# A fused two-layer graph network on eight cores: the head is rearranged, and TensorE forms the last graph's residual and its centred transpose

## The chip, the cores and the metric

The kernel runs on all 8 cores of one Trainium2 chip. Each core works on 4 of the 32 graphs and exchanges nothing with the others. The metric is the device time of the slowest core in microseconds (us), the median over runs.

## What is computed

Per graph x is 256 nodes by 128 features and adj is a 256 by 256 mask. Layer 0 is a convolution branch and a message branch joined by a GRU gate, layer 1 an attention over the graph. Cut to what matters here:

```python
h  = relu(layernorm(x))
c  = relu(bn2(conv17(relu(bn1(conv1(h.T))))) + h.T).T
s  = h @ w_se.T + b_se                              # 3 columns
A  = exp(-(squared distances of the rows of s))     # mask is adj
n  = A @ relu(h @ w_msg.T + b_msg)
gi, gh = [c, n] @ w_ih.T + b_ih, h @ w_hh.T + b_hh
r, z = sigmoid(gi_r + gh_r), sigmoid(gi_z + gh_z)
x1 = x + (1 - z) * tanh(gi_n + r * gh_n) + z * h
h  = relu(layernorm(x1))
Xp = h @ W_a;  S = Xp @ Xp.T;  m = norm of each row of S
att = softmax(where(adj > 0, leaky(S / (m * m.T)), masked), axis=2)
out = x1 + elu(att @ h + bias)
```

## The kernel before

The kernel is written engine by engine: each engine has a fixed list of calls, and semaphores alone tie the lists together. An engine does its list in order, so a call that waits holds back all that stands behind it on its engine. The graphs are b = 0 to 3 of a core; two neighbouring graphs are a pair k, and the convolution and the distance stage work by pairs. A graph has NT = 2 tiles t of 128 nodes. Names in the trace drop the graph's number (`xn`, `gru`, `edge`), and all of PSUM is one tensor `bank` with 8 banks that tables at the top hand out.

**Head.** SyncE issues x of graph 0, then `mids` (message and attention weights), the 17 convolution taps in four loads (`raw`), x of graphs 2 and 3, adjacency and gate weights (`g_w`). ScalarE's queue issues x of graph 1 (L526), `smalls` (batch-norm vectors and the conv1 weights, L527) and `bias_rows` (L528). VectorE takes the moments of graph 0 and 1 (`moments1`, L641 and L645), splits the bias rows into a rounded part and a rest (`split_bias`, L658 and L661, which waits for `bias_rows`), and then normalizes (`xn1_`, L651). GpSimd computes 1/sqrt(var) by a power (`rstd1_`, L366 and L369) and the five steps of `norm_consts` (L385 to L393). TensorE multiplies the identity by itself 13 times (`warm`, L968), transposes `xn` of graph 0 (`hT_`, L973), warms twice more, and goes on to graph 1, `conv1` (L979) and `messages` (L986, L989).

**Middle.** The 17-tap convolution of a pair is split into sums and differences of even and odd taps in three products of rounded parts (`conv2_common`, `conv2_odd`, `conv2_even`, all L1020); between them stand distances, messages and the gate products (`gate_...`, L962 to L964). `gate_z_c(3)` is the last gate product of the last graph.

**Tail of a graph.** ScalarE forms z (`update`, L496), VectorE `candidate` (L732), ScalarE tanh (L501), VectorE `keep_` (L742), `state_share` (L736, z times h) and `new_state` (L276, their sum in `gru`). TensorE transposes it (`gruT_`, L1101), VectorE adds x (`residual1`, L747), takes the moments (`moments2`, L753 and L757), GpSimd makes `rstd` (L373, L375), VectorE normalizes (`xn2_`, L763; `h2b_`, L770), TensorE transposes (`h2T_`, L1107), ScalarE applies the relu (`h2_cols`), TensorE projects (`xp`, L1112), ScalarE copies (`xp_cols`), TensorE makes the scores (L1116). ScalarE takes row norms (L507) and the leaky part (L512), GpSimd the inverse root (L379), TensorE spreads it over the rows (`imag_row_`, L1122), VectorE scales (`scaled`, L777) and masks (`masked`, L784), ScalarE exponentiates (`prob_`, L517), TensorE transposes (L1129), a copy brings it back (`probT_cols`), TensorE multiplies (`pv`, L1137), and ScalarE's `u_exp_` (L523) with VectorE's `u_neg_`, `elu_`, `result` (L794, L798, L293) make the output, which SyncE stores.

## Time and profile before

| what | us |
|---|---|
| median of 3 runs (lowest, highest) | 78.83 (78.22, 79.81) |
| the profiled execution, its own time | 79.06 |
| its span, first to last instruction, slowest core (core 1) | 77.2 |
| spans of the eight cores, shortest and longest | 74.5, 77.2 |
| busy on core 1: TensorE matmul, VectorE, ScalarE, GpSimd | 67.7, 58.8, 45.2, 15.1 |

The span is that of one profiled execution; what lies outside it (1.86 us here) is in the measured time too. A row of a timeline gives start, duration, engine, line, operation, tiles and shape, and in brackets how long the engine was idle before it and what released it. A fused row (x4) starts with its first instruction.

### The profile page before, as it was taken

The numbers are of one execution on the slowest core, as the hardware profiler recorded it, in microseconds if no ns is written. First come the engines' busy times: TensorE is split into PE (matmuls) and PEld (weight loads), VectorE is DVE, ScalarE is ACT, GpSimd is POOL, SyncE is SP. The second block draws the span as 40 slices with busy tenths as digits, with TensorE's granted clock in tenths as the row PEclk, the third lists the DMA queues.
The fourth block names the chain that finished last, engine by engine and source line by source line (L and its number), as shares of the span: only waits on it lengthen the run. The fifth ranks groups of instructions, "written<-read, shape, count | busy, mean of one in ns | idle before, by whom it ended". The sixth has DMA issues, their size and how long they took to land.

```text
span 77.2 us, 1598 instructions; the slowest of 8 cores (74.5 to 77.2 us)
## 1 busy us (share of the span) xinstructions
PE 67.7 (88%) x458; PEld 60.2 (78%) x458; DVE 58.8 (76%) x216; ACT 45.2 (59%) x129; POOL 15.1 (20%) x55
## 2 busy tenths in 40 slices
PE   2993499999999999999999999999999798879900
PEld 2992475999988789999998899999966378669700
DVE  3152980999999679945389299699899898999980
ACT  0600148990479951824388733056589799999810
POOL 5468500033500000000000006004007543210000
PEclk9999758999999999999999999999999999999999
DMA  0957999996000000000000000000000000000052
GB/s 1 257 82 222 329 332 306 314 298 239 19 0 0 0 0 0 4 8 0 0 0 0 0 0 8 0 0 0 0 0 4 0 0 0 0 0 8 30 173 69
DMA packets 2892, 5.22 MB, mean 68 GB/s; under 512 B 322, under 2 KB 1732, under 8 KB 2884
## 3 DMA queue, kind: packets, MB, share of 16 engines
q1 hardware_dynamic: 2592, 4.92, 21.8%
q10 hardware_dynamic: 292, 0.20, 0.9%
q14 instruction: 4, 0.03, 0.4%
q8 instruction: 4, 0.07, 0.4%
HBM read 4.60 MB, written 0.52 MB: 66 GB/s over the span
## 4 chain that ended last, share of the span: by engine, by line
PE 71%; ACT 11%; DMA 7%; DVE 4%; issue 2%; ACTq 1%; DVEq 0%
PE bank L1020 25%; DMA bias_rows<-bias_dram 7%; PE bank L964 6%; PE bank L963 6%; PE bank L962 5%; PE bank L1013 4%; ACT edge L517 3%; PE bank L989 3%; PE bank L1112 3%; PE bank L979 3%; PE bank L1116 3%; ACT xn L523 3%; PE bank L1005 2%; PE bank L973 2%; ACT adjT L507 2%
## 5 line engine op out<-in xcount | busy, mean ns | idle before, releaser
L373 POOL TENSOR_TENSOR var<-mv,eps 128x2 f32<-128x2 f32 x4 | 1.3, 328 | 35.7 <-DVE mv L757 35.7
L968 PE MATMUL bank<-ident 128*128 128x128 f32 x34 | 6.8, 368 | 1.5 <-POOL ident L407 1.5
L968 PEld LDWEIGHTS bank<-ident 128*128 128x128 f32 x34 | 6.3, 280 | 1.5 <-POOL ident L407 1.5
L211 ACT ACTIVATE hT<-bank 128x256 f32<-128x256 f32 x4 | 1.5, 382 | 9.2 <-PE bank L973 9.2
L1020 PE MATMUL bank<-cv_hi,c_wl 128*128 128x256 f32 x34 | 5.5, 295 | 0.0
L1020 PE MATMUL bank<-cv_hi,c_wh 128*128 128x256 f32 x34 | 5.4, 290 | 0.0
L1020 PE MATMUL bank<-cv_lo,c_wh 128*128 128x256 f32 x34 | 5.2, 290 | 0.0
L1137 PE MATMUL bank<-r_t,raw 128*128 128x128 f32 x32 | 4.9, 287 | 0.1
L1020 PEld LDWEIGHTS bank<-cv_hi,c_wl 128*128 128x128 f32 x34 | 4.6, 189 | 0.3
L1020 PEld LDWEIGHTS bank<-cv_hi,c_wh 128*128 128x128 f32 x34 | 4.6, 189 | 0.1
L1137 PEld LDWEIGHTS bank<-r_t,raw 128*128 128x128 f32 x32 | 4.3, 190 | 0.5 <-ACT raw L208 0.3
L1116 PE MATMUL bank<-z_t 128*128 128x256 f32 x16 | 4.2, 386 | 0.5 <-ACT z_t L208 0.5
L1020 PEld LDWEIGHTS bank<-cv_lo,c_wh 128*128 128x128 f32 x34 | 4.4, 189 | 0.1
L473 ACT ACTIVATE n_hi<-bank 128x256 fp32r<-128x256 f32 x4 | 1.5, 385 | 4.8 <-PE bank L1013 4.8
L517 ACT ACTIVATE edge<-edge,rmin 128x256 f32<-128x256 f32 x8 | 4.1, 521 | 0.0
L1013 PE MATMUL bank<-edge,msg 128*128 128x256 f32 x16 | 4.1, 379 | 0.0
L973 PE MATMUL bank<-ident,xn 128*128 128x128 f32 x8 | 2.1, 353 | 2.3 <-DVE xn L651 2.3
L777 DVE SCALAR_TENSOR_TENSOR edge<-bank,imag,edge 128x256 f32<-128x256 f32 x8 | 3.7, 480 | 0.4 <-PE bank L1122 0.4
L1020 PE MATMUL bank<-cv_hi,c_sh 128*128 128x256 f32 x18 | 3.9, 309 | 0.0
L962 PE MATMUL bank<-h_hi,g_wh 128*128 128x256 f32 x12 | 3.8, 318 | 0.0
L258 DVE TENSOR_TENSOR edge<-edge,adjT 128x512 f32<-128x512 f32 x4 | 2.7, 681 | 1.4 <-ACT edge L469 1.4
L1116 PEld LDWEIGHTS bank<-z_t 128*128 128x128 f32 x16 | 2.7, 190 | 1.2 <-ACT z_t L208 0.9
(153 smaller groups left out, 224.9 us busy)
## 6 DMA issues: line engine op xcount, KB each, us to landing
adjT<-adj_t_dram SPq DMA_DIRECT2D x2, 512.0 KB, 9.9
adj_in<-adj_dram SPq DMA_DIRECT2D x2, 512.0 KB, 12.2
raw<-w_taps_dram SPq DMA_DIRECT2D x3, 256.0 KB, 6.7
g_w<-w_gates_dram SPq DMA_DIRECT2D x1, 576.0 KB, 10.2
out_dram<-msg SPq DMA_DIRECT2D x4, 128.0 KB, 1.7
x_in<-x_dram SPq DMA_DIRECT2D x3, 128.0 KB, 7.1
raw<-w_taps_dram SPq DMA_DIRECT2D x1, 320.0 KB, 6.4
mids<-mid_dram SPq DMA_DIRECT2D x1, 130.0 KB, 3.0
```

Source lines behind the costliest of these rows:

```text
L258: eng.tensor_tensor(edge[b][:, :, :], edge[b][:, :, :], adjT[k][:, g * NT:(g + 1) * NT, :], ALU.mult).then_inc(edge_done[b], 1)
L517: act.activation(att[b][:, t, :], att[b][:, t, :], ACT.Exp, scale=-1.0, bias=rmin[b][:, t:t + 1], accum_out=rsum[b][:, t:t + 1]).then_inc( ...
L777: dve.scalar_tensor_tensor(att[b][:, t, :], ps_cols(BANK_IMAG[b]), imag[b][:, t:t + 1], att[b][:, t, :], ALU.mult, ALU.mult).then_inc(an_d ...
L962: pe.matmul(out, w_hi, v_hi, start=start, stop=False, skip_group_check=shared)
L963: pe.matmul(out, w_hi, v_lo, start=False, stop=False, skip_group_check=shared)
L964: return pe.matmul(out, w_lo, v_hi, start=False, stop=stop, skip_group_check=shared)
L968: pe.matmul(bank[:, n, 0:P], ident[:, :], ident[:, :], start=True, stop=True)
L973: last = pe.transpose(bank[:, BANK_HT[b], t * P:(t + 1) * P], xn1[b][:, t, :], ident[:, :])
L1013: last = pe.matmul(ps_cols(BANK_NMP[b]), msg[b][:, m, :], edge[b][:, m, :], start=(m == 0), stop=(m == NT - 1))
L1020: last = pe.matmul(out, (w_lo if term == LH else w_hi)[:, m, :], (v_lo if term == HL else v_hi)[:, :, of], start=(start and n == 0), stop= ...
L1116: pe.matmul(ps_cols(BANK_SCORE[NT * b + t]), xpT[b][:, t * P:(t + 1) * P], xpT[b][:, :], start=True, stop=True).then_inc(score_mm, 1)
L1137: last = pe.matmul(bank[:, BANK_PV[NT * b + t], 0:D], probT[b][:, m, t * P:(t + 1) * P], h2b[b][:, m, :], start=(m == 0), stop=(m == NT - 1))
```

## The change

**Loads.** x of graph 0 comes in two halves of 64 partitions, one issued by SyncE and one by ScalarE, so ScalarE's queue now issues half of x0, x1 and `smalls`. The bias rows travel inside `mids` (392 columns in place of 260), and the load of `bias_rows` is gone.

**Head.** `norm_consts` leaves GpSimd: VectorE forms the batch-norm variances (`norm_vars`, which waits for `smalls`) ahead of `xn1_(0)`, their inverse roots ride in the last two columns of graph 1's `rstd1`, and VectorE finishes them after `xn1_(1)`. `split_bias` follows them. `warm` is 11 in place of 13, and the two `warm` ahead of `hT_(1)` and the two single ones near the end are gone.

**Last graph.** For graph 3 (`LATE`, `JOINT`) TensorE adds up x + 0.5 (share + keep) by products with the identity and with 0.5 times the identity, and next to it the centred transpose by products with `half_center` (0.5 I - 0.5/D), in place of `new_state`, `gruT_`, `residual1` and the transpose of the normalized rows. Relu and projection are applied to the centred values, and the deviation's inverse comes in afterwards, spread over the rows by TensorE and multiplied in by VectorE. ScalarE copies x1 out and forms the positive part of the result.

**Order.** The lists of VectorE, ScalarE, GpSimd and TensorE are written anew from `conv2` to the end, with new bank tables. Some roundings change engine: the first half of the even taps, `h_rounded(0)` and `(3)`, `c_rounded(0)` and `(3)`, `d_hi(1)` go to VectorE; `messages_out(0)` and `(1)`, `sums_rounded(1)`, `gate_rounded(1)` and `probT_cols(1, 0)` to ScalarE; `xp_cols(3)` to VectorE.

```diff
-            load_x(0)
+            sp.dma_start(x_in[0][0:64, :, :], x[0][0:64]).then_inc(x_loaded[0], 16)
             sp.dma_start(mids[:, :], mid).then_inc(mid_loaded, 16)
...
+            act.dma_start(x_in[0][64:128, :, :], x[0][64:128]).then_inc(x_loaded[0], 16)
             act.dma_start(x_in[1][:, :, :], x[1]).then_inc(x_loaded[1], 16)
             act.dma_start(smalls[:, :], small).then_inc(small_loaded, 16)
-            act.dma_start(bias_rows[0:Q + 1:Q, :], bias_in.broadcast_to([2, SE_EVEN])).then_inc(bias_loaded, 16)
...
+                if b == NORMS_WITH:
+                    pool.wait_ge(bn_step, 1)
+                width = NT + 2 if b == NORMS_WITH else NT
+                pool.tensor_tensor(rstd1[b][:, 0:width], var1[b][:, 0:width], half[:, 0:width],
+                                   ALU.pow).then_inc(rstd1_done, 1)
...
+            def norm_vars():
+                dve.wait_ge(small_loaded, 16)
+                dve.tensor_scalar(var1[NORMS_WITH][:, NT:NT + 2], norm["v"], 1.0, BN_EPS,
+                                  ALU.mult, ALU.add).then_inc(bn_step, 1)
...
+            def x1_cols(b):
+                act.wait_ge(stat2_done, b + 1)
+                act.activation(x1[b][:, :, :], ps_rows(BANK_GRU[b]), ACT.Copy).then_inc(x1_cols_done, 1)
...
+            def v_pos_(b, t):
+                act.wait_ge(pv_mm, NT * b + t + 1)
+                act.wait_ge(rinv_done, NT * b + t + 1)
+                act.activation(y_out[b][:, t, :], bank[:, BANK_PV[NT * b + t], 0:D], ACT.Relu,
+                               scale=rinv[b][:, t:t + 1]).then_inc(v_pos_done, 1)
...
+            def xp_scaled(b):
+                dve.wait_ge(xp_steps[b], XP_COLS)
+                dve.wait_ge(rrow_mm, LATE.index(b) + 1)
+                dve.tensor_tensor(xpT[b][:, :], ps_cols(BANK_RROW[b]), xpT[b][:, :], ALU.mult).then_inc(xp_steps[b], 1)
...
+            def joint_result(b, t):
+                dve.wait_ge(u_neg_done, NT * b + t + 1)
+                dve.wait_ge(v_pos_done, NT * JOINT.index(b) + t + 1)
+                dve.scalar_tensor_tensor(y_out[b][:, t, :], elu[b][:, t, :], -1.0, y_out[b][:, t, :],
+                                         ALU.add, ALU.add).then_inc(y_done[b], 1)
...
+            def x1_base(b):
+                pe.wait_ge(x_loaded[b], X_PARTS[b] * 16)
+                for t in range(NT):
+                    pe.matmul(ps_rows(BANK_GRU[b])[:, t, :], ident[:, :], x_in[b][:, t, :], start=(t == 0), stop=False,
+                              skip_group_check=True)
...
+            def x1_keep(b):
+                pe.wait_ge(keep_done, b + 1)
+                for t in range(NT):
+                    last = pe.matmul(ps_rows(BANK_GRU[b])[:, t, :], nn[b][:, t * P:(t + 1) * P], half_ident[:, :],
+                                     start=False, stop=True, skip_group_check=True)
+                last.then_inc(gruT_mm, 1)
...
+            def centered_keep(b):
+                pe.wait_ge(keep_done, b + 1)
+                pe.matmul(ps_cols(BANK_H2T[b]), half_center[:, :], nn[b][:, :], start=False, stop=True,
+                          skip_group_check=True).then_inc(xp_steps[b], 1)
+
+            def row_scale(b):
+                pe.wait_ge(rstd2_done, b + 1)
+                for t in range(NT):
+                    last = pe.transpose(bank[:, BANK_RROW[b], t * P:(t + 1) * P],
+                                        rstd2[b][:, t:t + 1].broadcast_to([P, P]), ident[:, :])
+                last.then_inc(rrow_mm, 1)
...
-            warm(13, 0)
+            warm(11, 0)
             hT_(0)
-            warm(2, 1)
+            pe.wait_ge(hT_done[0], 1)
             hT_(1)
```

Three places of the lists follow. Here a name keeps its graph's number as its last digit (`xn10` is `xn1` of graph 0, `x13` is `x1` of graph 3). First VectorE at the start of the program, before:

```order
L641 BN_STATS stat11<-x_in1 128x6 x2
L645 BN_AGGR mv11<-stat11 128x2 x2
L658 CAST bias_parts<-bias_rows 1x132 x2
L661 TENSOR_TENSOR bias_parts<-bias_rows,bias_parts 1x132
L651 TENSOR_SCALAR xn10<-x_in0,mv10,rstd10 128x128 x2
L651 TENSOR_SCALAR xn11<-x_in1,mv11,rstd11 128x128 x2
L668 COPY c2_s<-raw 128x128
```

and now:

```order
L663 BN_STATS stat11<-x_in1 128x6 x2
L667 BN_AGGR mv11<-stat11 128x2 x2
L681 TENSOR_SCALAR var11<-smalls 128x2
L673 TENSOR_SCALAR xn10<-x_in0,mv10,rstd10 128x128 x2
L673 TENSOR_SCALAR xn11<-x_in1,mv11,rstd11 128x128 x2
L686 TENSOR_TENSOR bn_s<-rstd11,smalls 128x2
L688 TENSOR_TENSOR bn_m<-bn_s,smalls 128x2
L690 TENSOR_TENSOR bn_b<-smalls,bn_m 128x2
L694 CAST bias_parts<-mids 33x132
L696 TENSOR_TENSOR bias_parts<-mids,bias_parts 1x132
```

The reader of `bias_rows` ahead of the normalization is gone; a reader of `smalls` stands there, and the bias follows behind.

Second VectorE around `candidate(3)` (it writes `r_t3` from `bank`), before:

```order
L726 SCALAR_TENSOR_TENSOR r_t3<-r_t3,hn3 128x256
L747 SCALAR_TENSOR_TENSOR x12<-bank,x_in2 128x256
L732 TENSOR_TENSOR r_t3<-bank,r_t3 128x256
L753 BN_STATS stat22<-x12 128x6 x2
L757 BN_AGGR mv22<-stat22 128x2 x2
L736 SCALAR_TENSOR_TENSOR gru3<-z_t3,hT3 128x256
L742 SCALAR_TENSOR_TENSOR nn3<-z_t3,nn3 128x256
L276 TENSOR_TENSOR gru3<-gru3,nn3 128x256
L763 TENSOR_SCALAR hn2<-x12,mv22,rstd22 128x128 x2
L747 SCALAR_TENSOR_TENSOR x13<-bank,x_in3 128x256
```

and now:

```order
L761 SCALAR_TENSOR_TENSOR r_t3<-r_t3,hn3 128x256
L835 SCALAR_TENSOR_TENSOR edge0<-bank,imag0,edge0 128x256
L782 SCALAR_TENSOR_TENSOR x12<-bank,x_in2 128x256
L803 BN_STATS stat22<-x12 128x6 x2
L809 BN_AGGR mv22<-stat22 128x2 x2
L842 ISA edge0,rmin0<-edge0,adj_in0 128x256
L842 ISA rmin0 128x1
L767 TENSOR_TENSOR r_t3<-bank,r_t3 128x256
L771 SCALAR_TENSOR_TENSOR gru3<-z_t3,hT3 128x256
L816 TENSOR_SCALAR hn2<-x12,mv22,rstd22 128x128 x2
L777 SCALAR_TENSOR_TENSOR nn3<-z_t3,nn3 128x256
```

The first scaling and masking of graph 0 and the moments of graph 2 now stand ahead of `candidate(3)`, and the sum and the residual of graph 3 have left VectorE.

Third TensorE behind the last gate product, before:

```order
L1101 MATMUL bank<-ident,gru2 128x128 x2
L1107 MATMUL bank<-ident,hn1 128x128 x2
L1112 MATMUL bank<-c20,mids 128x256
L1112 MATMUL bank<-c21,mids 128x256
L1116 MATMUL bank<-z_t0 128x256 x2
L1116 MATMUL bank<-z_t1 128x256
L1101 MATMUL bank<-ident,gru3 128x128 x2
L1116 MATMUL bank<-z_t1 128x256
L1107 MATMUL bank<-ident,hn2 128x128 x2
```

and now:

```order
L1230 MATMUL bank<-c21,mids 128x256
L1195 MATMUL bank<-ident,xc3 128x128 x2
L1175 MATMUL bank<-x_in3,ident 128x128 x2
L1234 MATMUL bank<-z_t1 128x256 x2
L1182 MATMUL bank<-half_ident,gru3 128x128 x2
L1225 MATMUL bank<-ident,hn2 128x128 x2
L1188 MATMUL bank<-half_ident,nn3 128x128 x2
L1201 MATMUL bank<-gru3,half_center 128x256
L1230 MATMUL bank<-c22,mids 128x256
L1240 MATMUL bank<-ident,imag1 128x128 x2
L1206 MATMUL bank<-nn3,half_center 128x256
```

`gruT_(2)`, `h2T_(1)`, `xp(0)`, both `scores` of graph 0 and `imag_row_(0)` have moved ahead of the last gate product, and the new products of graph 3 stand behind it.

## Rows read from the trace of the kernel before

**Rows 1.** Waits of core 1: total us, times, longest.

```profile
DVE bias_parts L658 <- DMA bias_rows<-bias_dram: 2.3, 1, 2.3
```

**Rows 2.** Spans and mean granted TensorE clock, core by core.

```profile
core 1: 77.2 us, clock 0.976
...
core 3: 74.7 us, clock 1.000
```

**Rows 3.** Timeline of core 1, the head.

```profile
1.65 0.92 ACTq L528 DMA_DIRECT2D bias_rows<-bias_dram  x1
...
4.65 0.71 POOL L369 TENSOR_TENSOR rstd<-var,half 128x2 f32<-128x2 f32 x1
4.70 0.25 DVE L645 BATCH_NORM_AGGREGATE mv<-stat 128x2 f32<-128x6 f32 x2
...
5.27 0.65 SPq L351 DMA_DIRECT2D g_w<-w_gates_dram  x1
...
8.06 1.12 DVE L651 TENSOR_SCALAR xn<-x_in,mv,rstd 128x128 f32<-128x128 f32 x4
...
8.72 0.69 PE L973 MATMUL bank<-ident,xn 128*128 128x128 f32 x2 [2.28 <-DVE xn L651]
...
13.99 0.62 PE L1020 MATMUL bank<-cv_hi,c_sh 128*128 128x256 f32 x3
```

**Rows 4.** Timeline of core 3, the head.

```profile
4.06 0.49 DVE L641 BATCH_NORM_STATS2 stat<-x_in 128x6 f32<-128x128 f32 x2 [2.47 <-DMA x_in<-x_dram]
...
6.76 1.12 DVE L651 TENSOR_SCALAR xn<-x_in,mv,rstd 128x128 f32<-128x128 f32 x4
7.42 0.20 PEld L973 LDWEIGHTS bank<-ident,xn 128*128 128x128 f32 x2 [0.29 <-DVE xn L651]
...
11.43 0.61 PE L1020 MATMUL bank<-cv_hi,c_sh 128*128 128x256 f32 x3
```

**Rows 5.** Stretches of core 1: length, busy by engine, clock, DMA, GB/s.

```profile
9.65:12.30 2.65, 2.65 (x10) 1.72 (x9) 1.55 (x4) 1.44 (x4) 0.00 (x0) 0.54 1.07 331
14.00:56.10 42.10, 42.10 (x321) 39.74 (x320) 34.36 (x111) 24.01 (x58) 4.48 (x8) 1.00 0.12 37
...
56.75:75.00 18.25, 14.76 (x90) 11.29 (x88) 17.31 (x78) 16.05 (x62) 4.69 (x8) 1.00 0.06 20
```

**Rows 6.** Tile smalls on core 1: issue to landing.

```profile
DMA to landing us min/median/max: 3.2/3.2/3.2
```

**Rows 7.** Chain of core 1 in order of time: start, us, what.

```profile
56.36 0.22 PE bank L1107 x2
56.57 0.43 PE bank L1112 x2
...
59.51 0.43 PE bank L1116 x2
```

**Rows 8.** Timeline of core 1, the tail.

```profile
56.17 0.47 ACT L496 ACTIVATE z_t<-bank,gate_b 128x256 f32<-128x256 f32 x1 [0.58 <-PE bank L964]
...
58.08 0.42 DVE L742 SCALAR_TENSOR_TENSOR nn<-z_t,nn 128x256 f32<-128x256 f32 x1
...
60.05 0.49 DVE L753 BATCH_NORM_STATS2 stat<-x 128x6 f32<-128x128 f32 x2
...
60.57 0.25 DVE L757 BATCH_NORM_AGGREGATE mv<-stat 128x2 f32<-128x6 f32 x2
...
60.76 0.48 DVE L777 SCALAR_TENSOR_TENSOR edge<-bank,imag,edge 128x256 f32<-128x256 f32 x1
...
61.40 0.43 DVE L784 CUSTOM_DVE_ANT_0 edge<-edge,adj_in 128x256 f32<-128x256 f32 x1
...
65.42 1.03 PE L1116 MATMUL bank<-z_t 128*128 128x256 f32 x4
...
73.96 0.61 DVE L798 SCALAR_TENSOR_TENSOR xn<-bank,rinv,xn 128x128 f32<-128x128 f32 x2
```

**Rows 9.** DMA issues of the page: KB each, us to landing.

```profile
g_w<-w_gates_dram SPq DMA_DIRECT2D x1, 576.0 KB, 10.2
```

More of the change, by code:

```diff
@@ L12 @@
 T = G * NT
+LATE = (3,)
+JOINT = (3,)
 C = G * N
@@ L862, in _ @@
             keep_(0)
+            state_share(0)
+            new_state(dve, 0)
+            pos_(0)
+            edge_product(dve, 2)
             d_lo(dve, 1)
+            residual1(0)
+            stats2(0)
+            state_share(1)
+            gated(1)
+            aggregates2(0)
+            candidate(1)
+            n_lo_(2)
             pos_(1)
+            keep_(1)
+            xn2_(0)
+            new_state(dve, 1)
+            hb_sum(dve, 1)
             h_rest(dve, 3)
-            state_share(0)
-            gated(1)
-            new_state(dve, 0)
-            hb_sum(dve, 1)
-            edge_product(dve, 2)
-            residual1(0)
-            candidate(1)
-            moments2(0)
-            edge_product(dve, 3)
-            keep_(1)
-            state_share(1)
-            new_state(dve, 1)
-            n_lo_(2)
-            xn2_(0)
+            residual1(1)
+            stats2(1)
+            edge_product(dve, 3)
+            h2b_(0)
+            aggregates2(1)
             conv2_cols(2)
             conv2_cols(3)
-            residual1(1)
             c_lo_(2)
-            moments2(1)
-            h2b_(0)
+            xn2_(1)
+            c_rounded(dve, 3)
+            c_lo_(3)
             n_lo_(3)
-            c_lo_(3)
             gated(2)
-            xn2_(1)
+            centered(3)
+            h2b_(1)
             candidate(2)
@@ L951, in _ @@
             result(dve, 2, 1)
+            joint_result(3, 0)
+            u_neg_(3, 1)
             result(dve, 2, 0)
-            u_neg_(3, 1)
-            elu_(3, 0)
-            elu_(3, 1)
-            result(dve, 3, 0)
-            result(dve, 3, 1)
+            joint_result(3, 1)
         @block.tensor
@@ new lines, in _ @@
+            conv2_common(1, 1, HH)
+            gate_hn(2)
+            gate_in_c(1)
+            conv2_common(1, 2, LH)
+            gate_r_n(1)
+            dist(2)
+            gate_z_c(1)
+            conv2_even(1, 0, HH)
+            conv2_common(1, 2, HH)
+            gate_r_c(1)
+            pe.wait_ge(ed_done, 3)
+            gruT_(0)
+            conv2_common(1, 0, LH)
+            nmp(2)
+            conv2_odd(1, 0, HL)
+            conv2_odd(1, 1, HL)
+            conv2_odd(1, 1, HH)
@@ L1265, in _ @@
+            gate_z_h(3)
+            imag_row_(0)
+            gruT_(2)
+            gate_in_n(3)
+            gate_in_c(3)
             gate_z_n(3)
-            gate_in_c(3)
             gate_z_c(3)
-            pe.wait_ge(r_t_done, 4)
-            gruT_(2)
-            h2T_(1)
-            xp(0)
+            pe.wait_ge(x1_done, 3)
             xp(1)
-            scores(0, 0)
+            pe.wait_ge(leaky_done, 2)
+            centered_base(3)
+            x1_base(3)
+            scores(1, 0)
@@ L1274, in _ @@
             pe.wait_ge(gw_done, 4)
-            scores(0, 1)
-            scores(1, 0)
-            pe.wait_ge(leaky_done, 1)
-            gruT_(3)
             scores(1, 1)
+            x1_share(3)
             h2T_(2)
-            pe.wait_ge(x1_done, 4)
-            imag_row_(0)
+            x1_keep(3)
+            centered_share(3)
             xp(2)
+            pe.wait_ge(leaky_done, 4)
+            imag_row_(1)
+            centered_keep(3)
+            probT_(0, 0)
             scores(2, 0)
-            pe.wait_ge(leaky_done, 4)
```

581 lines of the change are left out of this document (308 added, 273 removed).

## The prediction

> **What bounds the kernel now.** I read the waits first, then the cores, then the head's timeline, then stretches and the tail. The longest wait of an engine that others need at once is VectorE's for the bias rows, 2.3 us [rows 1]. VectorE was free at 4.95 (4.70 + 0.25) and GpSimd had graph 0's inverse deviation at 5.36 (4.65 + 0.71), yet the normalization began at 8.06 [rows 3], since `split_bias` stands ahead of it and waited until 7.2 for two rows of 132 numbers. TensorE, its warm-up over, sat idle for 2.28 us and began the transpose at 8.72. The reader is to see a second loss behind it: from 9.65 to 12.30 core 1 had a granted clock of 0.54 [rows 5], nearly all of it at the lower level, 1.2 GHz. Core 3 is the control: its bias came earlier, the normalization began at 6.76, TensorE had waited 0.29 us, and its mean clock is 1.000 [rows 2, 4]. From the normalization to the first convolution product core 1 took 5.93 us (13.99 - 8.06), core 3 took 4.67 (11.43 - 6.76); the clock cost 1.26 us. From there on nothing depends on the head but its end: span less start of normalization is 69.1 on core 1 and 67.9 on core 3, and the difference of 1.2 is the clock again. A microsecond gained at the normalization is therefore a microsecond of the span.
>
> From 14.00 to 56.10 TensorE has no idle time (42.10 of 42.10), VectorE is busy 34.36 [rows 5]. So TensorE's list bounds the middle, and what is put into it costs its full length. From `candidate(3)` at about 56.75 to the last result at 75.0 VectorE is busy 17.31 of 18.25 and ScalarE 16.05 [rows 5]: the tail is bound by VectorE, with ScalarE and the last graph's chain close behind.
>
> **The head, part by part.** The bias load goes, and with it the wait. In its place `norm_vars` waits for `smalls`. The trace does not show `smalls` as the third load of ScalarE's queue, so its landing is bounded by two rows. It took 3.2 us from an issue at 1.17 [rows 6]; half of x0 goes ahead of it, so its issue moves to about 1.65 and by this row it lands at 4.85, before VectorE is free. The other bound is what stood in that third place at that time: the bias load, issued at 1.65, landed near 7.2 [rows 1, 3]. I take the first, because it is the same transfer. The Trainium skill (DMA: Bandwidth & Descriptors, "Why a DMA increments its semaphore by 16 and not by 1") says that a copy is spread over the largest number of DMA engines, at most 16, that divides its slowest dimension on both sides. By this rule two bias rows went over two engines and 128 rows of `smalls` go over sixteen, which speaks for the first bound; were the place in the queue what counts, the forecast would be the first rival below.
>
> With `smalls` at 4.85: `norm_vars` at 4.95, about 0.2 us for a step of two columns with its hand-over, and `xn1_(0)` at 5.4, bound by GpSimd. `xn1_(1)` must wait for the second power: 5.36 plus 0.2 plus 0.71 gives 6.3, where it stood 0.6 behind the first before, so 0.3 later. The list of TensorE now waits for the relu of graph 0 ahead of `hT_(1)`, about 0.4 us, in place of two warm products of the same length; I give this 0.2. The first convolution product comes at 5.4 + 4.67 + 0.3 + 0.2 = 10.6, against 13.99. TensorE ends 11 warm products at about 5.7 and starts `hT_(0)` at 6.05, idle for 0.4, so the clock should stay at 2.4 GHz as on core 3. `norm_consts` and the bias (five small steps, under 1.5 us in all) stand behind `xn1_(1)` and are needed only by the first activations 1.5 us later: nothing. Halving x0 over two queues: nothing, as both halves were in flight with x1 anyway; bounds plus and minus 0.3. The slowest of eight cores counts: core 3's moments began at 4.06, half a microsecond behind core 1's, and I charge this, so the head gives 3.4 - 0.5 = 2.9 us.
>
> **The middle.** Ahead of the last gate product TensorE additionally does `gruT_(2)` and `h2T_(1)` (0.22 each), `xp(0)` (0.43), two scores (0.43 each) and `imag_row_(0)` (0.22) [rows 7]: 1.95 us. The gates end 42.1 + 1.95 = 44.05 after the first convolution product, and `candidate(3)` starts 0.65 later, at 44.7; before it was 56.75 - 13.99 = 42.8. The swaps of roundings between VectorE and ScalarE have cover: VectorE has 7.7 us and ScalarE 18 us of idle time in that stretch [rows 5]. Without that cover each would cost its 0.4. The same cover takes `centered(3)`, two operations of 0.3 on VectorE, and GpSimd's two new constant matrices, which that engine (4.48 busy of 42.1) makes between the two layers.
>
> **The tail.** VectorE's work from `candidate(3)` on, 17.31 us before. What moves ahead of it: scaling 0.48, masking 0.43 with 0.09 of read-out, the moments of graph 2 at 0.49 + 0.25 [rows 8], together 1.73. What goes: `new_state(3)`, `residual1(3)` and `probT_cols(1, 0)`, each a 128x256 operation of 0.42 as in [rows 8], 1.26; two `elu_` of 0.30, 0.6. What comes: `xp_cols(3)` and `xp_scaled(3)`, 0.84; the wider `u_neg_` and `joint_result`, 0.3. Sum 17.31 - 1.73 - 1.26 - 0.6 + 1.14 = 14.86; with the same idle time of 0.94 this is 15.8. VectorE ends 44.7 + 15.8 = 60.5 after the first convolution product, against 75.0 - 13.99 = 61.0: 0.5 us gained. ScalarE gains three or four operations (x1, two positive parts, a copy, less one copy, near 1.1 us) and has some 2.5 us of graph 0 moved ahead of `update(3)`; it ends no later. The last graph's chain gets shorter: from `keep_` at 58.08 to the scores at 65.42 were 7.3 us [rows 8], through sum, transpose, residual, moments, root, normalization and transpose. Now the centred projection needs none of these. But TensorE's list has 4.9 us of other products between the last gate and the end of `centered_keep(3)`, and 2.4 us more up to the scores (copies in between hidden), so they come 7.5 us behind the gates in place of 9.3. The extra 1.95 us ahead of the gates eat that. What is late next is VectorE, so I count only its 0.5.
>
> **Sum.** The profiled execution took 79.06 with a span of 77.2. 79.06 - 2.9 - 0.5 = 75.66; it lay 0.23 above the median of the runs, so about 75.5.
>
> **Rivals.**
>
> *The wait moves to `smalls`.* For it: third place in the same queue at the same time as the bias, whose landing spread over more than a microsecond between cores. Against it: its own 3.2 us. Then `xn1_(0)` starts at 7.4, TensorE idles for 2.35 us, the clock falls as on core 1, and the first convolution product comes at 7.4 + 4.67 + 1.26 + 0.2 = 13.5. The head gives 0.5, the tail 0.5: 77.8.
>
> *The middle does not follow.* The list starts three microseconds earlier, the data do not. The gate weights land at 5.27 + 10.2 = 15.5 [rows 3, 9], and ScalarE's new list has them ahead of `h_cols(2)`, with VectorE's splits behind. I see some 1.5 us of waits of TensorE there that before were covered; against it, TensorE's first eight microseconds of convolution need none of it. 75.5 + 1.5 = 77.0.
>
> *The chain was the bound.* If the idle time of VectorE in the tail was the last graph's chain, it goes, and ScalarE's moved work counts in full: 0.94 and half a microsecond more, 74.0.
>
> *Slower.* One mechanism: on VectorE `candidate(3)` stands behind the first scaling and masking of graph 0, which wait for scores, norms, root and `imag_row_(0)`. From `xp` of graph 0 at 56.57 to its scaling at 60.76 were 4.2 us [rows 7, 8]. In the new list `xp(0)` stands 5.9 us of products ahead of the end of the gates, so the scaling is ready 1.7 us early. Each microsecond beyond this slack delays the last graph's whole chain by one. To end slower than before with the head as forecast it must be late by 1.7 + 3.4 = 5.1 us; if the head fails as in the first rival, 2.7 suffice. Graph 0 three to four microseconds later than I read it, in a failed head, gives about 80.6.
>
> **How the numbers follow.** Forecast 0.54, the chain 0.12, the middle 0.14, the wait on `smalls` 0.15, slower 0.05. About 2 per cent (1.6 us) is what a measurement of this kernel can tell from no change, so faster means under 77.25: forecast and chain nearly whole (0.65) and most of the middle case (0.11), 0.76. Within 2 per cent are the case of `smalls` and the rest, 0.20, slower 0.04. The range holds forecast, chain and middle case and stops short of 77.8: 73.7 to 77.6. The unknown costs (landing of `smalls` up to 2.4 us, the halved x0 0.3) lie in it but for the worst landing.
>
> **What would show it.** The head is right if `xn1_(0)` starts between 5.3 and 6.1 on all cores, the wait for `bias_rows` has no successor above 0.5 us on VectorE, the clock is 1.00 between 6 and 14 us, and the first convolution product is near 10.6 to 11.1. The middle is right if TensorE is idle for less than 0.5 us from there to the last gate product, some 44 us later. The tail is right if VectorE is busy for 14 to 15.5 us from `candidate(3)` on, and if the scores of graph 3 come 7 to 8 us behind the gates. The prediction is wrong if VectorE waits for `smalls`, if the clock falls again, or if TensorE waits in the convolution for splits of weights.

## The result and the profile after

The changed kernel took 83.19 us in the median of 4 runs (83.1 to 83.45). The kernel before, run beside it, took 79.32 us (78.22 to 80.26). The ratio is 1.059 (95% interval 1.041 to 1.077): slower, where 75.5 us and faster were forecast. The profiled execution took 83.1 us with a span of 81.3 on core 2. The experiments ran later; beside them the kernel before took 77.4 to 78.7 us, so ratios carry over between the two, absolute times do not to better than a microsecond or two. Ratios leave out executions in which one die was over 1 per cent longer at a lower clock, or whose time was over 1.5 per cent above the fastest of the same kernel, so a median can lie above what its ratio says.

Spans and mean granted clocks, core by core, of the changed kernel:

```profile
core 2: 81.3 us, clock 0.937
core 3: 80.1 us, clock 0.994
...
core 7: 78.2 us, clock 0.978
```

Before, the slowest span was 77.2 at 0.976 [rows 2]. Seven of eight cores are now above 80. The head of core 2, its timeline (start, duration, engine and line; in brackets the idle time ahead and what ended it):

```profile
0.74 0.55 SPq L354 DMA_DIRECT2D x_in<-x_dram  x1
0.75 0.57 ACTq L547 DMA_DIRECT2D x_in<-x_dram  x1
1.34 0.57 SPq L355 DMA_DIRECT2D mids<-mid_dram  x1
1.36 0.83 ACTq L548 DMA_DIRECT2D x_in<-x_dram  x1
...
2.21 0.45 ACTq L549 DMA_DIRECT2D smalls<-small_dram  x1
...
3.67 0.49 DVE L663 BATCH_NORM_STATS2 stat<-x_in 128x6 f32<-128x128 f32 x2 [2.21 <-DMA x_in<-x_dram]
...
4.80 0.71 POOL L384 TENSOR_TENSOR rstd<-var,half 128x2 f32<-128x2 f32 x1
...
6.05 0.49 DVE L663 BATCH_NORM_STATS2 stat<-x_in 128x6 f32<-128x128 f32 x2 [1.61 <-DMA x_in<-x_dram]
...
8.79 0.17 DVE L681 TENSOR_SCALAR var<-smalls 128x2 f32<-128x2 f32 x1 [1.96 <-DMA smalls<-small_dram]
8.86 0.60 DVE L673 TENSOR_SCALAR xn<-x_in,mv,rstd 128x128 f32<-128x128 f32 x2
...
9.13 1.01 POOL L384 TENSOR_TENSOR rstd<-var,half 128x4 f32<-128x4 f32 x1 [2.03 <-DVE var L681]
...
9.52 0.44 PE L1047 MATMUL bank<-ident,xn 128*128 128x128 f32 x2 [2.92 <-DVE xn L673]
...
10.18 0.60 DVE L673 TENSOR_SCALAR xn<-x_in,mv,rstd 128x128 f32<-128x128 f32 x2 [0.71 <-POOL rstd L384]
...
11.38 1.97 PE L1053 MATMUL bank<-hT,smalls 128*128 128x256 f32 x4
...
16.37 0.99 PE L1094 MATMUL bank<-cv_hi,c_sh 128*128 128x256 f32 x3
```

This answers to the head before [rows 3]. Four things are to be seen.

1. ScalarE's queue issues half of x0 at 0.75, x of graph 1 at 1.36 and `smalls` at 2.21. I had put the issue of `smalls` at 1.65.
2. Graph 0's inverse deviation is ready at 5.51 (4.80 + 0.71), close to the 5.36 forecast. But x of graph 1 arrives only at 6.05 and `smalls` at 8.79, and both stand ahead of `xn1_(0)` on VectorE. So it starts at 8.86, 0.8 us later than before the change.
3. The second power waits for `smalls` too and is wider (1.01 us), so `xn1_(1)` is 1.3 us behind `xn1_(0)`.
4. TensorE is idle for 2.92 us, and behind that its products run at half the rate. The four passes of `conv1` then take 1.97, and the first convolution product comes at 16.37, 7.5 us behind the start of the normalization. It was 5.9 on core 1 and 4.7 on core 3 before [rows 3, 4].

Stretches of core 2 (busy time of TensorE, its weight loads, VectorE, ScalarE and GpSimd, then granted clock, DMA share, GB/s):

```profile
10.00:13.00 3.00, 2.07 (x6) 1.32 (x6) 2.54 (x11) 1.29 (x4) 0.14 (x1) 0.57 1.02 327
13.00:16.30 3.30, 3.30 (x11) 2.33 (x11) 2.32 (x8) 3.30 (x9) 0.00 (x0) 0.50 1.02 308
16.30:20.00 3.70, 3.70 (x19) 3.70 (x19) 3.41 (x12) 1.59 (x5) 2.11 (x5) 0.50 0.68 238
20.00:60.20 40.20, 40.20 (x296) 37.60 (x296) 30.84 (x101) 21.24 (x55) 4.87 (x13) 0.99 0.01 2
```

The granted clock is at the lower level (0.5 of 2.4 GHz, 1.2 GHz) until beyond 20 us. Before, it was at 0.54 in one stretch of 2.65 us [rows 5]. The low clock now reaches 4 us into the convolution, where TensorE has no idle time.

The middle and the tail of core 7, whose first product was at 15.02 and whose clock was low only ahead of it:

```profile
15.00:59.10 44.10, 44.10 (x332) 41.50 (x331) 36.84 (x120) 24.63 (x63) 6.97 (x17) 1.00 0.09 29
```

```profile
59.90:76.10 16.20, 13.88 (x92) 11.56 (x91) 15.04 (x69) 14.81 (x57) 4.01 (x6) 1.00 0.05 18
```

Three rows of its timeline, the candidate of graph 3, the scores of graph 3 and the last result:

```profile
59.91 0.42 DVE L767 TENSOR_TENSOR r_t<-bank,r_t 128x256 f32<-128x256 f32 x1
...
66.79 1.03 PE L1234 MATMUL bank<-z_t 128*128 128x256 f32 x4
...
75.31 0.28 DVE L867 SCALAR_TENSOR_TENSOR msg<-xn,msg 128x128 f32<-128x128 f32 x1
```

TensorE has no idle time from the first product to the last gate product (44.10 of 44.10). `candidate(3)` comes 44.9 us behind the first product, the scores 7.7 us behind the gates, the last result ends 60.6 behind the first product. So the middle and the tail did what was forecast of them (44.05, 44.7, 7.5 and 60.5), yet the span ends 63.2 us behind the first product (78.2 - 15.02), exactly as before (77.2 - 13.99). The whole loss lies ahead of the first product or in the low clock behind it, and a gain of 0.4 us is missing at the very end (VectorE ended 61.0 behind the first product before, and ends 60.6 behind it now).

### The profile page after: what moved, and what is told of

Read it like the earlier page. It is cut to its first block, busy times and chain, and to the rows that moved or that the text cites. A ratio compares the mean times of both kernels' runs of the same rounds, so it can differ in the third digit from the quotient of the medians.

```text
span 81.3 us, 1630 instructions; the slowest of 8 cores (78.2 to 81.3 us)
## 1 busy us (share of the span) xinstructions
PE 71.6 (88%) x464; PEld 64.3 (79%) x464; DVE 59.3 (73%) x219; ACT 45.3 (56%) x130; POOL 15.6 (19%) x54
## 4 chain that ended last, share of the span: by engine, by line
PE 74%; DMA 8%; DVE 8%; issue 3%; ACTq 2%; POOL 1%; DVEq 0%; POOLq 0%
PE bank L1094 26%; DMA smalls<-small_dram 8%; PE bank L1036 6%; PE bank L1038 5%; PE bank L1037 5%; PE bank L1063 4%; PE bank L1234 4%; PE bank L1087 4%; PE bank L1053 3%; PE bank L1230 2%; PE bank L1079 2%; PE bank L1060 2%; PE bank L1047 1%; POOL rstd L384 1%; DVE xn L861 1%
## 5 line engine op out<-in xcount | busy, mean ns | idle before, releaser
L389 POOL TENSOR_TENSOR var<-mv,eps 128x2 f32<-128x2 f32 x4 | 0.8, 198 | 32.1 <-DVE mv L809 32.1
L1042 PE MATMUL bank<-ident 128*128 128x128 f32 x22 | 5.1, 428 | 1.5 <-POOL ident L418 1.5
L1094 PE MATMUL bank<-cv_hi,c_wh 128*128 128x256 f32 x34 | 6.3, 324 | 0.0
L1042 PEld LDWEIGHTS bank<-ident 128*128 128x128 f32 x22 | 4.8, 331 | 1.5 <-POOL ident L418 1.5
L1094 PEld LDWEIGHTS bank<-cv_hi,c_wh 128*128 128x128 f32 x34 | 5.4, 227 | 0.1
L395 POOL TENSOR_TENSOR imag<-mag,half 128x2 f32<-128x2 f32 x4 | 3.2, 799 | 8.8 <-ACT adjT L522 8.8
L663 DVE BATCH_NORM_STATS2 stat<-x_in 128x6 f32<-128x128 f32 x8 | 1.9, 284 | 3.8 <-DMA x_in<-x_dram 3.8
L1047 PEld LDWEIGHTS bank<-ident,xn 128*128 128x128 f32 x8 | 1.0, 157 | 4.4 <-DVE xn L673 3.2
L1094 PE MATMUL bank<-cv_lo,c_sh 128*128 128x256 f32 x18 | 4.2, 329 | 0.0
## 6 DMA issues: line engine op xcount, KB each, us to landing
g_w<-w_gates_dram SPq DMA_DIRECT2D x1, 576.0 KB, 10.1
```

Of the source, the lines that this page charges most:

```text
L395: pool.tensor_tensor(imag[b][:, :], mag2[b][:, :], half[:, 0:NT], ALU.pow).then_inc(imag_done, 1)
L1042: pe.matmul(bank[:, n, 0:P], ident[:, :], ident[:, :], start=True, stop=True)
L1047: last = pe.transpose(bank[:, BANK_HT[b], t * P:(t + 1) * P], xn1[b][:, t, :], ident[:, :])
L1094: last = pe.matmul(out, (w_lo if term == LH else w_hi)[:, m, :], (v_lo if term == HL else v_hi)[:, :, of], start=(start and n == 0), stop= ...
```

## The experiments

Theory: half of x0, put ahead on ScalarE's queue, pushes x of graph 1 and `smalls` back; both then land 2 to 4 us later; the variance step carries this to both normalizations; and TensorE's idle time costs its clock on top. Rivals: the middle and the tail cost the time; the larger second load on SyncE's queue (the bias is now in it) delays everything; the clock costs nothing, as TensorE waits for data anyway.

### Graph 0's input whole again (e1)

```diff
-            sp.dma_start(x_in[0][0:64, :, :], x[0][0:64]).then_inc(x_loaded[0], 16)
+            load_x(0)
...
-            act.dma_start(x_in[0][64:128, :, :], x[0][64:128]).then_inc(x_loaded[0], 16)
```

> The changed kernel with graph 0's input as one load on SyncE's queue again, so that ScalarE's queue carries x of graph 1 and then the small vectors, as before the change; all else as changed. Queue theory (the half of x0 and the bigger second load push x1 and the small vectors behind): x1 lands near 4 us and the small vectors at 4.5 to 6.2, VectorE's variance step starts before 6.5 in place of 8.8, the first convolution product stands at 12 to 13 us in place of 16.4, and the run takes 77 to 79.5 us. Rival (the tail and the middle cost the time): the head moves, but the run stays above 81. Rival (the bigger load of weights on SyncE's queue delays all): x1 or the small vectors still land after 7.5 us and the run is within 1 us of 83.2.

77.31 to 80.66 us in four runs (median 79.37), the kernel before 77.36; there is no interval. The ratio of the medians is 1.026, that of the best run to the same median 1.00, where the changed kernel has 1.059. The four runs differ by single cores: in three of them one to three cores, with a mean granted clock near 0.95, have spans of 77 to 79, and most of the others are near 74; in the fourth, the run of 77.31, the longest span is 75.5. The timeline of core 1 (span 74.3):

```profile
0.74 0.41 ACTq L547 DMA_DIRECT2D x_in<-x_dram  x1
...
1.17 0.46 ACTq L548 DMA_DIRECT2D smalls<-small_dram  x1
...
5.76 0.17 DVE L680 TENSOR_SCALAR var<-smalls 128x2 f32<-128x2 f32 x1 [0.73 <-DMA smalls<-small_dram]
5.84 0.60 DVE L672 TENSOR_SCALAR xn<-x_in,mv,rstd 128x128 f32<-128x128 f32 x2
...
11.22 0.62 PE L1093 MATMUL bank<-cv_hi,c_sh 128*128 128x256 f32 x3
```

With the larger second load unchanged, `smalls` lands at 5.76 and the normalization starts 3 us earlier than in the changed kernel. The first product comes at 10.6 to 11.3 on seven cores, better than the 12 to 13 I expected. On core 6 it came at 13.37: there TensorE was idle for 0.86 us ahead of the transposes, and its clock fell. The two rivals about the tail and the second load fall.

### The norm constants behind both normalizations (e2)

```diff
-            norm_vars()
             xn1_(0)
             xn1_(1)
+            norm_vars()
             norm_consts()
```

GpSimd takes the root of the two variances in an operation of its own; the loads stay as in the changed kernel.

> The changed kernel with the same loads, but the variance step of the batch norms stands behind both normalizations on VectorE, and its root is an operation of its own on GpSimd. Theory: the first normalization starts near 5.5 to 6 us, the second 0.8 us behind x1 at 7.5 to 8.5; the first convolution product is bound by the small vectors (landing 8.2 to 9) and comes 0.5 to 1.5 us earlier than 16.4; run 80.5 to 82.5 us. Rival (the landing of the small vectors alone is the price, the order on VectorE is nothing): conv product within 0.3 us of 16.4 and run 83.

81.06 us, ratio 1.052 (1.044 to 1.060), in the range. Against the changed kernel's 1.059 (1.041 to 1.077) the times alone show no difference; the traces do. The normalization starts at 6.0 to 7.7, bound by x of graph 1, and the cores part: first product at 11.5 to 12.3 on three cores (spans 74.8 to 75.6), at 14.1 to 14.5 on five (77.2 to 79.2). I had expected the first product 0.5 to 1.5 us earlier; it came some 2 to 5 us earlier. On the five cores `conv1` took 1.92 to 2.08, on the three 1.40. So the order on VectorE is a part of the loss, and TensorE's rate takes the gain back on five of the eight cores.

### TensorE kept busy until the data are there (e3)

```diff
-            warm(11, 0)
+            warm(17, 0)
             hT_(0)
+            warm(2, 1)
             pe.wait_ge(hT_done[0], 1)
```

> The changed kernel with 17 warm products in place of 11 and two between the transposes of graphs 0 and 1, so that TensorE is busy until about 9.3 us. The landings stay as they are. Clock theory: the granted clock does not stay at the lower level for 10 us, the first convolution product comes about 1.3 us earlier (15.1) and the stretch behind it loses no further time: the run takes 80 to 81.5 us. Rival (the low clock costs nothing, as TensorE waits for data anyway): within 0.5 us of 83.2.

79.4 us, ratio 1.026 (1.021 to 1.031), against 1.059 of the changed kernel: below my range of 80 to 81.5. Core 6, the slowest (span 77.5):

```profile
9.04 0.17 DVE L681 TENSOR_SCALAR var<-smalls 128x2 f32<-128x2 f32 x1 [1.61 <-DMA smalls<-small_dram]
9.12 0.60 DVE L673 TENSOR_SCALAR xn<-x_in,mv,rstd 128x128 f32<-128x128 f32 x2
...
11.43 1.40 PE L1053 MATMUL bank<-hT,smalls 128*128 128x256 f32 x4
...
14.50 0.62 PE L1094 MATMUL bank<-cv_hi,c_sh 128*128 128x256 f32 x3
```

The data are as late as before (9.12 against 8.86), but `conv1` takes 1.40 in place of 1.97 and the first product follows the normalization by 5.4 us in place of 7.5. Span less start of the normalization is 68.4 here (77.5 - 9.12) and was 72.4 in the changed kernel (81.3 - 8.86). By these two cores the slow TensorE cost 4.0 us, half ahead of the first product and half behind it. The two ratios differ by 0.033, some 2.6 us, with 0.018 of uncertainty on the changed kernel's, so the size is less sure than the sign. The rival that the clock costs nothing falls.

### Both mendings, with many and with few warm products (e4, e5)

e4 is e1 and e2 together with `warm(13, 0)` and `warm(2, 1)`; e5 the same with 11 and 2.

> Both edits of the first two kernels together, and the warm products as before the change (13, and 2 between the transposes). Theory: first normalization near 5.5 us, TensorE idle for less than 0.5 us ahead of it, clock full, first convolution product at 10.8 to 11.5, run 75 to 76.5 us, which is faster than the kernel before. Rival (the new middle and tail are slower once the head is early, as the data do not follow): conv product as said, but TensorE has idle time later and the run is 77 to 79.

> The changed kernel with graph 0's input whole on SyncE's queue, the norm constants behind both normalizations, and 11 warm products with 2 between the transposes: the kernel of the fourth experiment with two warm products fewer. There the last warm product ended at 7.45 on the slowest core while the normalization was ready at 5.7. Theory: the transpose of graph 0 starts at 6.0 to 6.6, the first convolution product at 10.3 to 10.9 on all cores, span 73.7 to 74.2, run 76.0 us, 1 to 2 per cent under the kernel before. Rival (fewer warm products let the clock fall): one or more cores at a mean clock under 0.98 and a first product at 12 or later, run 77 to 79.

e4: 76.45, 76.51, 83.53 and 83.89 us, ratio 0.990 (0.985 to 0.994) by the first two; in the last two, four cores had a mean clock of 0.84 to 0.92. e5: 76.09 us, ratio 0.985 (0.982 to 0.988), and 0.983 (0.977 to 0.990) when run again. Both as expected: in the profiled run every core of e5 has its first product at 10.4 to 11.0 and a span of 73.7 to 74.3. Three rows of core 1 of e5:

```profile
5.70 0.60 DVE L674 TENSOR_SCALAR xn<-x_in,mv,rstd 128x128 f32<-128x128 f32 x2 [0.44 <-POOL rstd L381]
...
7.80 1.40 PE L1054 MATMUL bank<-hT,smalls 128*128 128x256 f32 x4
...
10.92 0.61 PE L1095 MATMUL bank<-cv_hi,c_sh 128*128 128x256 f32 x3
```

### The same, with TensorE left idle (e12)

```diff
-            warm(11, 0)
+            warm(5, 0)
             hT_(0)
-            warm(2, 1)
```

> The kernel of e5 with 5 warm products in place of 11 and none between the transposes: the loads, and the times at which the data are ready, stay as they are, but TensorE is idle for about 2 us ahead of the first transpose. Clock theory: the granted clock is 0.5 for several microseconds from the transposes on, the first convolution product comes 1.3 to 2 us later than in e5 (12 to 12.9) and the stretch behind it loses up to 2 more; run 78 to 80 us. Rival (an idle TensorE costs nothing where it waits for data, and the loss of the changed kernel is all late data): within 0.4 us of 76.1.

79.31 us, ratio 1.026 (1.014 to 1.039): 3.2 us over e5 with the same loads. Two rows of core 0, and the stretch that holds them:

```profile
6.54 0.69 PE L1048 MATMUL bank<-ident,xn 128*128 128x128 f32 x2 [2.51 <-DVE xn L674]
...
8.18 1.96 PE L1054 MATMUL bank<-hT,smalls 128*128 128x256 f32 x4
```

```profile
6.50:13.10 6.60, 6.09 (x18) 3.94 (x19) 5.02 (x20) 4.59 (x11) 0.97 (x2) 1.00 1.00 301
```

The cost is as expected, the sign that I named for it is not: the granted clock reads 0.99 or more on every core, and yet `conv1` takes 1.96, as at 0.5. The first product comes 7.3 us behind the normalization (13.16 - 5.88), e5's 5.2. Core 3 of the changed kernel shows the same: 0.994, and a first product at 16.54. So the durations of known products are to be read, not the clock column alone. Why the column reads 1.00 beside half the rate stays open.

### The halving by itself (e7)

The kernel before, with nothing but x0 in two halves, one ahead on each queue.

> The kernel before the change, with one edit: graph 0's input in two halves, one ahead on each queue. Queue theory (the half ahead on ScalarE's queue pushes x of graph 1, the small vectors and the bias behind): x of graph 1 lands at 6 to 7.3 in place of 3.4 to 4.2, the bias later than 7.2, the normalization of graph 0 starts at 8.5 to 10, and the run is 1.5 to 5 us slower than the kernel before. Rival (the halving is harmless and the bigger second load on SyncE's queue or the waits were the cause): within 0.5 us.

83.13 us, ratio 1.075 (1.066 to 1.084), more than the 1.5 to 5 us that I expected. This one edit loses as much as the whole change, within the intervals. Core 6, the slowest (span 80.7):

```profile
1.34 0.82 ACTq L527 DMA_DIRECT2D x_in<-x_dram  x1
...
2.19 0.45 ACTq L528 DMA_DIRECT2D smalls<-small_dram  x1
2.68 1.04 ACTq L529 DMA_DIRECT2D bias_rows<-bias_dram  x1
...
6.50 0.49 DVE L642 BATCH_NORM_STATS2 stat<-x_in 128x6 f32<-128x128 f32 x2 [2.43 <-DMA x_in<-x_dram]
...
9.01 1.11 DVE L652 TENSOR_SCALAR xn<-x_in,mv,rstd 128x128 f32<-128x128 f32 x4
```

Against [rows 3] all that follows on ScalarE's queue is issued a microsecond later, and the normalization starts at 9.01 in place of 8.06. Over the eight cores it starts at 8.1 to 10.4, where it was 6.7 to 8.1. TensorE's rate comes on top: on core 6 `conv1` took 1.96 and the first product stands at 16.41, 7.4 us behind the normalization.

### The time of issue, or the halves? (e8, e9, e10)

e8 is the changed kernel with `smalls` ahead of x of graph 1, behind the half. e9 is e5 with one line ahead of the issue of `smalls`, x0 whole:

```diff
+            act.wait_ge(pads_made, 1)
             act.dma_start(smalls[:, :], small).then_inc(small_loaded, 16)
```

e10 is e5 with two halves again, both on SyncE's queue.

> The changed kernel with the small vectors ahead of graph 1's input on ScalarE's queue, behind the half of graph 0's input. Theory (the time of issue decides, not what the transfer carries: issued at about 1.35 it lands when graph 1's input did): the small vectors land at 6 to 7.3, and graph 1's input, issued near 1.8, at 7.5 to 9; since the moments of graph 1 stand ahead of the variance step on VectorE, the first normalization comes at 8 to 9.5 as before this edit, and the run is within 1 us of 83. Rival (the small vectors are slow in themselves): they land after 8 again, graph 1's input by 7.5.

> The kernel of e5 with one wait ahead of the small vectors on ScalarE's queue, for a semaphore that GpSimd raises near 2.1 us, so that they are issued at about 2.1 as in the changed kernel, and not at 1.18; graph 0's input stays whole and graph 1's input is issued at 0.75. Theory (the time of issue decides where a load lands): the small vectors land at 7.5 to 9, against before 7.16 in e5; both normalizations stay at 5.7 and 6.6, but the first activations of graph 0 come 1 to 2 us later, the first convolution product at 11.5 to 13.5 and the run takes 77 to 79. Rival (the half ahead of them is what slows them, not the time): they land by 6.5 and the run is within 0.4 us of 76.1.

> The kernel of e5 with graph 0's input in two halves, both on SyncE's queue, so that ScalarE's queue issues graph 1's input and the small vectors at 0.75 and 1.2 as in e5. Theory (the halving hurts only by what it pushes back on its queue): graph 0's input lands at most 0.8 us later, the second load of weights and the taps are issued 0.5 us later; run within 1 us of 76.1. Rival (two loads of 64 partitions are slow in themselves and hold up all that is in flight): graph 1's input lands behind 5 us although its issue is early, and the run is over 78.

e8: 83.58 us, ratio 1.080 (1.076 to 1.084). Now x of graph 1, issued at 2.10 to 2.22, is the late one (8.1 to 8.6), and the time is the changed kernel's. e9: 78.94 us, ratio 1.013 (1.007 to 1.019), as expected. e10: 80.15 us (78.79 to 80.36, no interval); even its cores with a mean clock of 0.99 and more have spans of 75.2 to 76.3, where e5's have 73.7 to 74.6, so the expectation of a time within 1 us of e5's missed: the second half itself comes late. The waits in question, e9 on core 7 first, then e10 on core 1:

```profile
2.12 0.35 ACTq L551 DMA_DIRECT2D smalls<-small_dram  x1
...
9.11 0.17 DVE L683 TENSOR_SCALAR var<-smalls 128x2 f32<-128x2 f32 x1 [1.58 <-DMA smalls<-small_dram]
```

```profile
DVE stat L665 <- DMA x_in<-x_dram: 4.2, 1, 4.2
```

And two issues of e10 on core 0:

```profile
1.14 0.46 ACTq L551 DMA_DIRECT2D smalls<-small_dram  x1
...
1.97 0.58 SPq L356 DMA_DIRECT2D mids<-mid_dram  x1
```

One table holds over all runs with `smalls`, read for each of the eight cores as its issue plus the time to its landing. Issued at 1.14 to 1.18 us (before, e1, e4, e5, e10 to e14) it landed at 3.3 to 7.8, median 5.2. Issued at 1.35 (e8): 5.7 to 6.5. Issued at 2.07 to 2.22 (the changed kernel, e2, e3, e7, e9): 7.4 to 9.3, median 8.3. One microsecond later at the issue is some 3.1 at the landing. The other loads follow it: x of graph 1 issued at 1.35 came at 6.0 to 7.3 in the changed kernel, issued at 2.1 to 2.2 (e8) at 8.1 to 8.6; the second half of x0 in e10, issued at 1.35, at 5.2 to 5.7, where my expectation had it at most 0.8 later than 3.1 to 3.9. That halves slow other loads by being halves is not borne out: in e10 `smalls` landed at 3.3 to 5.9. A half takes longer to issue (0.54 to 0.58) than a whole load (0.37 to 0.41).

Why the later loads take longer from issue to landing is not settled, but the time of issue is not all of it. In e10 the second half holds SyncE's queue, so `mids` (196 KB) is issued at 1.97 in place of 1.17 (e5), and `smalls`, issued as early as in e5, lands at 3.6 in the median, where the other runs with that issue have medians of 4.8 to 5.6. What SyncE's queue has issued by then counts as well: a `smalls` issued at 2.2 has `mids` and the first taps (320 KB, issued at 1.96 on core 2 of the changed kernel) ahead of it. No run moved the weights alone.

### The smallest repair (e11)

```diff
-            split_bias()
             xn1_(0)
             xn1_(1)
+            split_bias()
```

> The kernel before the change, with one edit: the split of the bias rows stands behind both normalizations on VectorE. Theory (the head's wait was the loss that my prediction named, and a microsecond gained at the normalization is one of the span): the normalization of graph 0 starts at 5.1 to 5.7, the first convolution product near 10.3 to 10.8 or 1 us later where the bias holds up the first message product, the run 1 to 2.5 us faster than the kernel before. Rival (the middle and the tail of the old order do not follow an earlier head): within 0.7 us of the kernel before.

76.37 us, ratio 0.987 (0.983 to 0.991), at the lower end of the expected gain. The one line gives 1.3 per cent, as much as e5 within the intervals. First product at 10.1 to 11.3 on all cores, spans 73.5 to 74.5.

### Graph 3 in its old form (e6)

The kernel of e5 with graph 3's new state, residual, normalization and transpose as before the change. Of the edit, a part of TensorE's list:

```diff
-            x1_share(3)
             h2T_(2)
-            x1_keep(3)
-            centered_share(3)
+            gruT_(3)
...
             pe.wait_ge(an_done, 4)
+            h2T_(3)
             xp(3)
```

> The kernel of e5 with graph 3's last stages as before the change: the new state is added up on VectorE, transposed, its residual and normalization made on VectorE, then transposed and projected; the order of all else is kept. Theory (residual and centred transpose by TensorE shorten the last graph's chain, but VectorE or TensorE binds the tail): 0.3 to 1.5 us slower than e5. Rival (the new form of graph 3 buys nothing, only the order of the rest does): within 0.3 us of e5. Rival (it costs, through 9 more TensorE operations in a list without idle time): 0.3 to 1 us faster than e5.

80.01 us, ratio 1.031 (1.024 to 1.038), 3.9 us over e5, more than twice my upper end. On core 1 TensorE is busy for 4.08 of 5 us from 55 to 60 and for 2.87 of 5 from 60 to 65. `h2T_(3)` did not start until 62.60, with TensorE idle for 1.09 us ahead of it, waiting for VectorE's normalization. A part of the 3.9 us is TensorE's clock: the cores with a mean of 0.97 have spans of 77.2 to 77.5, the two of 76.0 have 0.987 and 1.000, and these are 2 us over e5. This is the price of the old form in this order, not of the old form on its own: the kernel before with its head mended (e11) equals e5 within the intervals. Form and order together bring little. That this order needs the new form is how I read the two; the new form in the old order was not run.

### Graph 2's last result ahead of graph 3's (e13, e14)

```diff
             result(dve, 2, 1)
+            result(dve, 2, 0)
             joint_result(3, 0)
             u_neg_(3, 1)
-            result(dve, 2, 0)
             joint_result(3, 1)
```

> The kernel of e5 with one call moved on VectorE: the last result of graph 2 stands ahead of both results of graph 3, and not between them, so that SyncE issues graph 2's store before VectorE ends graph 3. Store theory (VectorE ends 60.6 behind the first product as forecast, but the store of graph 2, ready 0.2 to 0.4 us ahead of graph 3's, holds SyncE's queue): the last store is issued 0.2 us earlier after the last result, the run is 0.1 to 0.4 us faster than e5. Rival (the order of the last results makes no difference, as VectorE's last operation comes later by what is moved ahead of it): within 0.1 us of e5.

> The kernel of e5 once more, on the same chip as the one with graph 2's result moved: 76.1 us, between 0.980 and 0.990 of the kernel before. It is there so that a difference of 0.2 us can be told.

76.2 us and ratio 0.980 (0.974 to 0.986), e5 again 76.39 and 0.983 (0.977 to 0.990). The run time does not settle it, since the intervals overlap; the traces do. Stores of core 1, e5 again first, then e13 (median issue ns, first and last start):

```profile
L352 SPq DMA_DIRECT2D out_dram<-msg x4: 332/346/429, 68.9 to 72.0; - x4
```

```profile
L352 SPq DMA_DIRECT2D out_dram<-msg x4: 332/338/348, 69.6 to 72.5; - x4
```

VectorE ended at 71.77 in the first and at 72.45 in the second, whose head was later. The last store began 0.2 us behind that in the first and at once in the second, and the span ended 2.6 us behind VectorE in the one (74.4 - 71.77) and 2.25 in the other (74.7 - 72.45). It is so on all eight cores: 2.5 to 2.75 us from VectorE's end to the span's in the one, 2.2 to 2.25 in the other, and 2.2 to 2.3 in the kernel before. The median span fell from 74.4 to 73.8. Some 0.4 us of that is the store of graph 2, which held the queue.

## Why the prediction was wrong, step by step

**The step that failed: "Halving x0 over two queues: nothing ...; bounds plus and minus 0.3."** In the kernel before, alone, it costs 5.7 us (e7, 83.13 against 77.44); taken back in the changed kernel (e1), the time falls from 1.059 of the kernel before to 1.026 in the median and 1.00 in the best run. I had priced the transfer, which is the same, and not the place of what stands behind it. The issue of `smalls` was put at 1.65, which leaves 0.40 us for the half and 0.40 for x of graph 1; they took 0.57 and 0.83, and it moved to 2.21.

**The landing of `smalls`, 4.85.** It came at 8.79. I chose between the row of the same transfer (3.2 us, [rows 6]) and the row of the same place in the queue (the bias, landed at 7.2) and took the first. The second was the right kind of row, and still 1.6 us too early, as the place itself had moved. The Trainium skill says in DMA: Bandwidth & Descriptors, section "Issuing engines are not separate DMA queues", that loads started by different engines run on the same 16 DMA engines, and that starting them from several engines saves only issue time. Here the trace agrees: two halves on two queues arrived at 3.4 to 4.1, one load on one queue at 3.2 to 4.1, and the issue became dearer. The rule on the number of DMA engines, which I had weighed for the early landing, was no guide to it: `smalls` took 6.6 us from issue to landing here (core 2) and 4.6 in e1 (core 1), the same 128 rows.

**The normalization, 5.4 for graph 0, 0.9 later for graph 1.** Given the landing, the working held: 5.26 to 5.91 in e1. The added wait carried the late landing through in full, to 8.86. The second normalization was sized 0.4 short, since the power of four columns takes 1.01 in place of 0.71 and starts behind `smalls`: 1.3 us behind the first.

**"Idle for 0.4, so the clock should stay at 2.4 GHz."** It was idle for 2.92, and the sum had nothing for the clock. The rival had a price, taken from one row as 1.26; it measured 4.0 (e3 against the changed kernel, slowest cores) and 3.2 (e12 against e5). The row came from a core whose low stretch ended before the convolution began; here it lasted 10 us.

**The sum of the head.** From forecast to measured the span went from 73.8 to 81.3. Of the 7.5 us, 3.5 are the start of the normalization (8.86 - 5.4) and 4.0 TensorE at its lower rate. Nothing is left for the middle and the tail, which is in part luck: the 0.4 us missing at the end is made up by the 0.5 that I had charged for the slowest core.

**The middle** came true to 0.1 us: no idle time, 44.1 for 44.05. The rival "the middle does not follow" is out.

**The tail.** VectorE's last result at 60.6 for 60.5, busy for 15.04 where 14.86 were summed. But of the 0.5 us little reached the span: graph 2's store stood ahead of the last on SyncE's queue (e13). I had ended the sum at VectorE and not at the last store.

**The rivals.** "The wait moves to `smalls`" is what happened, with 0.15; it gave 77.8. Its landing (7.2) was 1.6 us short and its clock term (1.26) 2.7 short. "Slower" rested on `candidate(3)` behind graph 0's scaling; VectorE shows no wait for that scaling on core 7, so this rival's side came true for another reason than its own. The range, 73.7 to 77.6, stopped short of the rival that happened, and even that was 5.4 us too low: it held the price of the clock at one row, whatever the length of the wait, where the late load sets both.

## What to carry to other kernels

In the first two microseconds count the issue time of each load and its place, not its own bytes alone: here what stood behind the added load was issued 1 us later and landed 3 us later. A wait put ahead of a first step costs its own lateness, and here TensorE's rate on top where the engine ran dry, so price both together, and bridge the gap with products until the data are there. Before a whole head is rebuilt, try the one line that takes the waiting call out of the way; here it gave as much as all the rest, within the intervals. And carry each sum to the last store.

## What the runs showed that I had not expected

- A granted clock of 1.00 beside products at half the rate: in e12 four passes of `conv1` took 1.96 us at 1.00, in e5 1.40 at 1.00, in the changed kernel 1.97 at 0.50. The Trainium skill (TensorE: Matmul & The Clock Gate, "Seeing it yourself") warns that the clock events of a trace have been seen unreliable; the trace agrees.
- In e1 one core's clock fell (first product 13.37, clock 0.951); ahead of the first transposes it was idle for 0.86 us, its seven neighbours for 0.58 or less. e5, which puts two products between the transposes, showed no such core in its five runs, but when run again one of six (78.41 us) had a core at 76.6 with a mean clock of 0.978. So the bridge makes this rarer (one run of eleven, where e1 has three of four) and does not rule it out.
- The length of the idle time alone does not tell what becomes of the rate. On core 1 of e7 TensorE was idle for 3.52 us, longer than the 2.92 on core 2 of the changed kernel, and yet `conv1` took 1.33 behind it:

```profile
9.69 0.44 PE L974 MATMUL bank<-ident,xn 128*128 128x128 f32 x2 [3.52 <-DVE xn L652]
...
10.69 1.33 PE L980 MATMUL bank<-hT,smalls 128*128 128x256 f32 x4
```

- `smalls` took 4.0 us to land in the median when issued at 1.14 to 1.18 and 6.2 when issued at 2.07 to 2.22: a load's latency grew with its time of issue within a single microsecond.
